# Another plan of steps, activation tables loaded by hand, and the first loads from two queues, in an eight-core macaron kernel

## What was changed

It has four parts. The plan is another one, for all steps, the dummy products and the splits of the chunks among them. Four first loads (constants, router bias, selector, the down weights of layer 0) are issued by ScalarE as its first instructions, and no longer by SyncE. ScalarE loads its activation tables by hand: silu and tanh share one set, exp and log another, and the square root has a third, and the load stands ahead of the step's wait. Two lines of bookkeeping follow the new plan: steps are numbered by TensorE's place, and the count of the router's products is taken ahead of the loop. The diff, with the plan cut to a few lines:

```diff
 PLAN = {
-    "prep0": (3, 25, 6, 8, 11, 12, 15, 24, 36, 29, 43, 51, 53),
-    "mamba0": (124, 130, 133, 136, 138, 141, 143, 145, 148, 151, 155, 157, 160, 172, 183, 175, 180, 186, 191,
-        193, 203, 209, 204, 222),
...
-    "split": (22, 10, 19, 35, 17, 31, 37, 26, 34, 60, 47, 55, 71, 64, 67, 86, 77, 82, 95, 84, 88, 117, 103,
...
-    "warm": (0, 1, 2, 4, 7, 9, 13, 14, 16, 18, 20, 33, 39, 49, 63, 121, 140, 182, 206, 207),
...
-    "late_warm": (689, 690, 691, 692, 693, 698, 699),
+        "prep0": (3, 31, 6, 8, 10, 12, 14, 21, 44, 30, 51, 59, 61),
+        "mamba0": (110, 116, 119, 121, 125, 126, 130, 132, 136, 139, 141, 144, 147, 151, 157, 153,
+        154, 159, 163, 166, 173, 179, 191, 195),
...
+        "split": (19, 15, 17, 24, 20, 22, 39, 28, 35, 52, 40, 46, 160, 53, 62, 172, 57, 64, 177,
...
+        "warm": (0, 1, 2, 4, 7, 9, 11, 13, 16, 18, 37, 47, 115, 192, 196, 199, 203, 204, 216, 219),
+        "late_warm": (186, 303, 687, 693, 696, 702, 849),
...
@@ -276,6 +275,12 @@
     "a_kv": ("dve",), "a_cum": ("pe",), "a_o": ("dve",), "a_t": ("pe", "act"), "a_i": ("pe", "dve")}
 
 
+GATE_TABLE, SCAN_TABLE, ROOT_TABLE = "silu_and_others", "natural_log_exp_and_others", "sqrt_and_others"
+TABLE_OF = {"uh": GATE_TABLE, "rt_a": GATE_TABLE, "m_u": GATE_TABLE, "m_z": GATE_TABLE,
+            "m_sp": SCAN_TABLE, "m_exp": SCAN_TABLE, "m_dt": SCAN_TABLE,
+            "a_mag": ROOT_TABLE}
+
+
 def program_steps():
 
 
@@ -286,7 +291,7 @@
         for s in chain:
             s.at = {e: next(plan) for e in engines_of(s)}
         steps.extend(chain)
-    steps.sort(key=lambda s: min(s.at.values()))
+    steps.sort(key=lambda s: s.at.get("pe", min(s.at.values())))
     number(steps)
     order = {e: sorted((s for s in steps if e in s.at), key=lambda s: s.at[e]) for e in ENGINES}
     flow_banks(order)
@@ -351,6 +356,10 @@
     xt_at, prep_of = {}, {}
     in_at, spec_at, cum_at, t_at = {}, {}, {}, {}
     norms, updates = [], [0] * len(SPAN_STARTS)
+    for s in sorted((s for s in steps if s.kind == "cb"), key=lambda s: min(s.at.values())):
+        s.by_pool = weighs_on_pool(s.b)
+        cbs[s.by_pool] += 1
+        scaled[s.b] = s.by_pool, cbs[s.by_pool]
     for s in steps:
         s.misc, s.mc = banks["misc"], banks["mc"]
         kind = s.kind
@@ -385,10 +394,6 @@
             uses[s.b] = s.buf, s.no + 1
         if kind == "rt_c":
             prep_of[s.call] = s.no
-        if kind == "cb":
-            s.by_pool = weighs_on_pool(s.b)
-            cbs[s.by_pool] += 1
-            scaled[s.b] = s.by_pool, cbs[s.by_pool]
         if kind in ("down", "ye"):
             s.first = s.k == PAIR_ORDER[s.layer][0]
             s.last = s.k == PAIR_ORDER[s.layer][-1]
@@ -632,15 +637,11 @@
                     .then_inc(x_loaded[span], 16)
 
             load_x(0)
-            sp.dma_start(const[:, 0:P + EXPERTS], const_dram[:, 0:P + EXPERTS]).then_inc(const_loaded, 16)
             load_chunk(0)
-            sp.dma_start(router_bias[:, 1, :], bias_dram.partition_broadcast(P)).then_inc(bias_loaded, 16)
             load_chunk(1)
             load_x(1)
             load_chunk(2)
-            sp.dma_start(sel[:, :], sel_dram).then_inc(sel_loaded, 16)
             load_chunk(3)
-            sp.dma_start(w_down[:, 0:down0], down_dram[:, 0:down0]).then_inc(down0_loaded, 16)
 
             for s in steps["sp"]:
                 if s.kind == "w_split":
@@ -871,8 +872,23 @@
 
         @block.scalar
         def _(act):
+            loaded = [None]
+
+            def table(name):
+
+                if loaded[0] != name:
+                    nc.scalar.preload_act_table_set(name)
+                    loaded[0] = name
+
+            act.dma_start(const[:, 0:P + EXPERTS], const_dram[:, 0:P + EXPERTS]).then_inc(const_loaded, 16)
+            act.dma_start(router_bias[:, 1, :], bias_dram.partition_broadcast(P)).then_inc(bias_loaded, 16)
+            act.dma_start(sel[:, :], sel_dram).then_inc(sel_loaded, 16)
+            act.dma_start(w_down[:, 0:down0], down_dram[:, 0:down0]).then_inc(down0_loaded, 16)
+            table(GATE_TABLE)
             for s in steps["act"]:
                 k = s.kind
+                if k in TABLE_OF:
+                    table(TABLE_OF[k])
                 if k == "w_split":
                     hi, lo, staged = chunk(s.t)
                     act.wait_ge(w_loaded[s.t % STAGES], 16 * (s.t // STAGES + 1))
```

More of the change, by code:

```diff
@@ L66 @@
 PLAN = {
[29 rows of a table removed]
-    "split": (22, 10, 19, 35, 17, 31, 37, 26, 34, 60, 47, 55, 71, 64, 67, 86, 77, 82, 95, 84, 88, 117, 103,
-        114, 149, 142, 146, 178, 144, 173, 201, 174, 185, 254, 184, 205, 210, 217, 216, 225,
-        242, 268, 292, 294),
-    "setup": (170, 500, 506, 508, 515, 518),
-    "warm": (0, 1, 2, 4, 7, 9, 13, 14, 16, 18, 20, 33, 39, 49, 63, 121, 140, 182, 206, 207),
-    "spread": (56, 59, 62, 66, 70, 73, 79, 81, 91, 94, 96, 98, 109, 112, 126, 128, 152, 154, 156, 159, 161,
[6 rows of a table removed]
-    "pairs": (23, 41, 27, 48, 61, 74, 40, 45, 52, 58, 68, 87, 46, 54, 57, 69, 76, 92, 65, 75, 72, 78, 85, 100,
[21 rows of a table removed]
-    "late_warm": (689, 690, 691, 692, 693, 698, 699),
[29 rows of a table added]
+        "split": (19, 15, 17, 24, 20, 22, 39, 28, 35, 52, 40, 46, 160, 53, 62, 172, 57, 64, 177,
+        113, 120, 269, 134, 155, 287, 222, 272, 433, 244, 276, 459, 368, 392, 462, 376, 396, 447,
+        468, 530, 551, 536, 573, 557, 594),
+        "setup": (123, 466, 473, 480, 509, 512),
+        "warm": (0, 1, 2, 4, 7, 9, 11, 13, 16, 18, 37, 47, 115, 192, 196, 199, 203, 204, 216, 219),
+        "late_warm": (186, 303, 687, 693, 696, 702, 849),
+        "spread": (63, 66, 70, 73, 76, 78, 82, 85, 87, 89, 94, 96, 101, 103, 114, 117, 140, 143,
[6 rows of a table added]
+        "pairs": (23, 27, 29, 38, 69, 77, 26, 32, 33, 42, 75, 84, 43, 48, 56, 67, 80, 90, 50, 55,
[20 rows of a table added]
 }
```

## The computation

```python
x = x + 0.5 * ffn0(layernorm(x))     # 8 experts, top 2, hidden 192, silu(x W1) * (x W3) -> W2
x = x + mamba(layernorm(x))          # conv of 4 taps, silu, softplus, scan over time with 16 states, gate silu(z)
x = x + 0.5 * ffn0(layernorm(x))
x = x + 0.5 * ffn1(layernorm(x))     # 8 experts, top 2, and one shared expert, hidden 256
x = x + attn(layernorm(x))           # real DFT of q, k, v; bind; cumulative sum over time; unbind
x = x + 0.5 * ffn1(layernorm(x))
```

```python
u = silu(conv(x_in) + conv_b)
dt = softplus(W_dt @ dt_lo + b_dt)
h = h * exp(dt * A) + dt * B * u     # one step of time
y = sum(h * C) + u * D_skip; y = y * silu(z); out = y @ W_out.T
```

## Where the time went without the edit

| what | value |
|---|---|
| time, median of 3 runs | 279.46 us (279.21 to 280.45) |
| span of the profiled execution, slowest core | 280.9 us |
| spans of the 8 cores | 273.8 to 280.9 us |
| PE (TensorE products) busy | 242.8 us, 86% |
| DVE (VectorE) busy | 179.4 us, 64% |
| ACT (ScalarE) busy | 159.7 us, 57% |
| POOL (GpSimd) busy | 138.0 us, 49% |
| DMA queue | 16.27 MB, 19.4% of 16 engines' span |

### Its profile

One profiled execution on the slowest core, in us unless ns is written; L12 is line 12 of the kernel. 1 busy time (PEld: TensorE's weight loads), 2 busy tenths in 40 slices (PEclk: granted clock), 3 DMA queues, 4 the chain that ended last, 5 costly groups with the idle time before them and its releaser, 6 DMA issues.

```text
span 280.9 us, 4654 instructions; the slowest of 8 cores (273.8 to 280.9 us)
## 1 busy us (share of the span) xinstructions
PE 242.8 (86%) x1463; PEld 195.6 (70%) x1463; DVE 179.4 (64%) x474; ACT 159.7 (57%) x324; POOL 138.0 (49%) x124
## 2 busy tenths in 40 slices
PE   8899999916609954989989999999899999999995
PEld 6788887803305422855746999988788898879994
DVE  1476349267998789779996627354497454875331
ACT  3467466996669852686844644461934467434450
POOL 2008564879733695119740264563317606470562
PEclk9979999986985699599999999999999999999999
DMA  3964811272533242123000000000000000000001
GB/s 67 304 141 138 236 47 37 63 265 86 144 85 113 93 122 85 46 75 122 29 1 2 0 2 0 0 2 1 2 0 1 2 0 4 1 0 2 0 4 37
DMA packets 9513, 16.58 MB, mean 59 GB/s; under 512 B 1288, under 2 KB 2832, under 8 KB 9360
## 3 DMA queue, kind: packets, MB, share of 16 engines
q1 hardware_dynamic: 9488, 16.27, 19.4%
HBM read 15.94 MB, written 0.33 MB: 58 GB/s over the span
## 4 chain that ended last, share of the span: by engine, by line
PE 53%; DVE 15%; ACT 12%; issue 10%; POOL 4%; DMA 4%; SPq 1%; DVEq 0%; ACTq 0%; POOLq 0%
PE y L767 14%; PE flow L681 9%; PE flow L682 8%; PE flow L683 8%; DVE decay L1163 6%; PE misc L741 3%; DMA x<-x_dram 3%; PE m_c L816 3%; ACT decay L990 2%; DVE scan L1170 2%; POOL val L1250 2%; ACT xn L883 1%; PE m_c L697 1%; PE misc L798 1%; DMA bc_sb<-bc_dram 1%
## 5 line engine op out<-in xcount | busy, mean ns | idle before, releaser
L1250 POOL TENSOR_TENSOR val<-val,spread_w 128x512 f32<-128x512 f32 x56 | 71.7, 1290 | 78.3 <-ACT spread_w L905 51.0
L681 PE MATMUL flow<-xt_hi,w_hi 128*128 128x256 f32 x240 | 77.1, 321 | 0.7 <-ACT val L913 0.5
L682 PE MATMUL flow<-xt_lo,w_hi 128*128 128x256 f32 x240 | 68.4, 285 | 0.0
L683 PE MATMUL flow<-xt_hi,w_lo 128*128 128x256 f32 x240 | 68.2, 284 | 0.0
L767 PE MATMUL y<-val,w_down 128*128 128x256 f32 x240 | 61.0, 383 | 0.8 <-POOL val L1250 0.6
L1099 DVE TENSOR_TENSOR val<-val,flow 128x512 f32<-128x512 f32 x56 | 38.0, 685 | 31.7 <-PE flow L683 20.6
L681 PEld LDWEIGHTS flow<-xt_hi,w_hi 128*128 128x128 f32 x240 | 46.3, 193 | 5.0 <-DVE xt_lo L1040 1.4
L767 PEld LDWEIGHTS y<-val,w_down 128*128 128x128 f32 x240 | 42.0, 190 | 8.2 <-POOL val L1250 2.2
L913 ACT ACTIVATE val<-flow 128x512 f32<-128x512 f32 x60 | 34.9, 597 | 21.6 <-PE flow L683 14.0
L682 PEld LDWEIGHTS flow<-xt_lo,w_hi 128*128 128x128 f32 x240 | 46.4, 193 | 0.6 <-issue 0.2
L1259 POOL TENSOR_TENSOR scan<-dtu,bc_sb 128x512 f32<-128x512 f32 x32 | 40.0, 1270 | 13.4 <-PE m_c L816 9.7
(11 more groups left out here) (152 smaller groups left out, 306.6 us busy)
## 6 DMA issues: line engine op xcount, KB each, us to landing
bc_sb<-bc_dram SPq DMA_DIRECT2D x32, 256.0 KB, 3.2
stage<-split_dram SPq DMA_DIRECT2D x15, 256.0 KB, 4.6
w_down<-down_dram SPq DMA_DIRECT2D x1, 1152.0 KB, 7.8
w_down<-down_dram SPq DMA_DIRECT2D x1, 768.0 KB, 9.3
sel<-sel_dram SPq DMA_DIRECT2D x1, 288.0 KB, 8.4
stage<-split_dram SPq DMA_DIRECT2D x1, 264.0 KB, 5.6
proj<-proj_dram SPq DMA_DIRECT2D x1, 257.5 KB, 3.8
x<-x_dram SPq DMA_DIRECT2D x2, 128.0 KB, 5.1
```

Source lines behind the costliest of these rows:

```text
L681: nc.tensor.matmul(out, w[0], xs[0], start=True, stop=False)
L682: nc.tensor.matmul(out, w[0], xs[1], start=False, stop=False)
L683: return nc.tensor.matmul(out, w[1], xs[0], start=False, stop=True)
L1250: tt(v, v, spread_of(s), ALU.mult).then_inc(cb_pool, 1)
```

## Timing with the edit

The edit cost 3.7% of the run time.

The changed kernel takes 289.9 us (median, 288.85 to 291.78) against 279.62 us before: 1.0368 times as long, with a 95% interval of 1.0328 to 1.0408. It was forecast to be faster and is 10 us slower.

A forecast was written before the change was run, and what follows sets the result against it. Bound by engines in turn: the scan (VectorE, ScalarE) from 60 to 100 us, TensorE from 150 us. Gains 1 + 2.6 + 0.5 + 1 = 5.1 us, less 0.6 us lost at the start, gave 275.0 us, between 270 and 280.5 us.

The forecast's parts named there:

- from 150 us on TensorE has no idle time to give: From 150 us on: TensorE busy 29.56 us of 30, so only fewer products or an earlier start could help.
- early table loads and the new order of the scan: In the middle: loads issued ahead of the wait and the order of the scan's steps may give 1 us more.
- The second x load goes out 1 us sooner and gains 1 us: At the start: second half of x issued about 1 us sooner, four loads being off SyncE; 1 us for the slowest core.
- The forecast's own way to a slower kernel: ScalarE held, down weights crowding first chunks, start 4 us later, new order leaving TensorE waiting: 282 us; chance of slower 0.13.
- Two table loads on the chain, 2.6 us: First-half softplus, on the chain releasing the scan: one table for exponential and logarithm removes two loads, 2.6 us.
- 0.5 us to the second half of the sequence: Second half of the sequence: same pair of loads dropped, partly hidden, one switch added for its gate; 0.5 us gained.

## Looking back

### Why the prediction was wrong

The forecast was 275.0 us, 4.5 us faster; the changed kernel took 289.9 us against 279.62 us, 10.3 us slower.

**The forecast treated the new order as a source of gain; it is the main loss, 7.0 of the 10.3 us.** It said that from 150 us on TensorE has no idle time to give, so that only fewer products or an earlier start could help there, put no cost on that stage in its sum, and gave 1 us of gain to early table loads and the new order of the scan. In a stage without slack a new order has little to gain and much to lose. With the tables by hand and the two queues, but the old order, the kernel took 282.87 us; with the new order 289.9 us, so the order costs 7.0 us. With the new order up to 176 us and the old one behind it, it took 284.3 us, 5.6 us less than with the new order throughout: most of the loss lies in the attention stage. The traces of all eight cores agree: behind the fourth of the eight feed-forward calls the old order takes 98.5 to 99.0 us, the new one 104.6 to 104.8 us and the mixed one 99.9 to 100.1 us. The largest single piece is one instruction. Right behind the first attention's cumulative sum, TensorE's next product writes the same accumulation bank and waits 2.03 us until VectorE has read the sums. Behind it the granted clock was 0.58 for 4 us, where its two levels are 2.4 and 1.2 GHz, and a product started every 0.21 us in place of every 0.12 us. With this step moved behind two steps of up products that do not use the bank (and its like in the second attention behind one, where it changed nothing), the kernel took 286.9 us, 3.0 us less by medians whose intervals overlap, and the trace shows 2.3 us less in just that stretch. The other 3.9 us of the 6.2 us that the trace shows behind the fourth call are smaller waits all over the stage, which no run separates; the cause is shown for the order of the stage and for the 2.3 us, and open for the rest. The diff shows the place of every step; the forecast did not look which steps of one bank had become neighbours.

**"The second x load goes out 1 us sooner and gains 1 us": it goes out 0.9 us sooner and arrives 2.2 us later.** The issue was taken for the arrival. Once the constants, the selector (288 KB) and the down weights (768 KB) are issued by ScalarE, they no longer queue behind x: they move beside it. In the mean of the eight cores x landed at 9.8 us before and at 12.0 us after, and the down weights at 14.6 and 12.0 us. The statistics on the second half of x started at 9.2 to 10.7 us before and at 11.1 to 12.5 us after, and with the old order the two queues cost 3.3 us (282.87 against 279.53 us), from x and the weight chunks together; how much of it is x alone was not separated. With the new order the cost is open. The Trainium skill says in "DMA: Bandwidth & Descriptors", section "Queues, rings and completion order", that SyncE and ScalarE each have one ring on the same 16 DMA engines, and that each engine takes packets from its rings in turn; the landing times here agree: the load of x, which stood ahead of 1 MB in one queue, took 6.6 us from issue to landing in the mean of the cores and takes 9.8 us now that it shares the engines with that 1 MB. The forecast's own way to a slower kernel, with 282 us, named down weights that crowd out the first weight chunks, so that all starts 4 us later, a ScalarE held up by its four issues, and an order that leaves TensorE waiting in its full stage. The third came true, and was given too small a price. Of the first a part did: the second to fourth chunk landed 0.8 to 1.8 us later in the mean, but the first call of the changed kernel ended at 33.3 to 35.5 us, against 32.7 to 35.6 us before, and so the start was not 4 us late. The second did not: the four issues took 0.43 to 0.45 us each, where that of the down weights had taken 2.52 us, and ScalarE's first normalization began at 5.57 us where it was 5.38 us before on the slowest core.

**"Two table loads on the chain, 2.6 us": gone, and worth nothing in the metric with the old order.** The exponential and the logarithm now run from one table, as the Trainium skill has it in "ScalarE: Activation LUTs", section "Table sets: the hidden batching unit", where one set holds both; the trace has no load between them. With the tables by hand alone the mean span of a core fell by 1.8 us, from 275.7 to 273.9 us, and the first mixer ended at 99.8 to 103.3 us in place of 103.0 to 106.3 us. But the time is that of the slowest of eight cores and stayed at 279.53 against 279.63 us. Behind the first mixer the cores part. In the profiles of that kernel and the kernel before, the next call took 36.6 to 37.5 us on eleven cores and 38.8 to 41.1 us on five. On just these five a small VectorE instruction of the normalization (128x2 elements) took 1.25 us in place of 0.15 us and TensorE waited 4.04 or 4.05 us for the normalization; a GpSimd product had begun 0.03 or 0.04 us before it on these and not on the others. On one of them the clock was 0.50 for 5 us behind that wait. Seven cores of eight were of the first kind before, and four of eight with the tables by hand. The sum took a gain on one core for a gain of the slowest, without a term for this. It also gave 0.5 us to the second half of the sequence, with one switch of tables added by the new order; the old plan with tables by hand has 15 loads and the new plan 17, so the order adds two. What the 0.5 us came to was not measured.

**The transfers of the scan were not in the sum.** Four of eight cores ended the first mixer at 109.3 to 111.2 us and the others at 104.1 to 106.6 us, where all were at 103.0 to 106.3 us before. The new plan holds back the loads of four weight chunks, and with them the projections and 1152 KB of down weights, until the scan's first coefficients are under way, and their longest landing rose from 5.5 to 7.9 us to 10.4 to 12.3 us. With these loads issued as soon as their buffers were free the kernel took 287.6 us, 2.3 us less than the changed one, with intervals that overlap, and the first mixer ended at 105.2 to 108.6 us; so this is a part of the loss and smaller than the cores' lateness suggested.

**VectorE's 12 us more of busy time** (179.4 to 191.7 us with the same instructions) was not foreseen either. Of the convolution's twelve products, four ran beside GpSimd and took 1.48 to 1.51 us, and eight did not and took 0.45 to 0.48 us, as all twelve had before. That is 4.0 of the 12.3 us; the rest is spread over other instructions and was not followed one by one. The Trainium skill, in "SBUF — State Buffer", section "Who interferes with whom", describes a port pair that VectorE and GpSimd share and that one of them holds for a whole instruction; the durations agree with waiting for a GpSimd instruction of 1.28 us or more. What this costs in time was not isolated: it is argued, not shown. The kernel with the new order up to 176 us and the old one behind took 1.4 us more than the one with the old order throughout by the medians, and 3.1 us more by the mean span of a core.

### What to carry to other kernels

When a plan of steps is replaced, look first at the stage where TensorE is full: list the steps that use one bank or buffer and have become neighbours there, because a stall of 2 us can cost nearly as much again in a lowered clock. A transfer given to another queue does not move out of the way of the first one, it moves beside it; count what arrives before a load and not when it is issued. And where the time is that of the slowest of several cores, a shorter chain on a typical core counts only if the cores that come late at the next narrow place get it too.

### What the runs showed of the hardware that was not expected

- TensorE's granted clock fell behind single waits: behind a wait of 2.03 us it was 0.58 over the 4 us that followed, behind one of 4.05 us 0.50 over 5 us, while behind one of 1.59 us at the same place on another core it stayed at 1.00. With the 2.03 us wait cut to gaps of 0.3 and 0.6 us it stayed at 1.00 too. The fall came on all eight cores of the changed kernel, at the end of waits of 2.03 to 2.06 us (from 0.3 us before to 0.8 us after it). The length of a wait alone does not decide: with the new order up to 176 us and the old one behind it, TensorE waited 1.75 us at 193 to 198 us on all eight cores, and with the old order and two queues 2.95 us behind the first mixer on seven, and the clock stayed at 1.00 behind each of these.
- A VectorE instruction on 128x2 elements that took 0.15 us on one core took 1.25 us on another core in the same execution, with a GpSimd product of 1.28 us beside it. Which of the two it took sorts all 24 cores of the three profiled kernels with the old order by the length of the call that follows.
- The same program on eight cores with the same shapes of data splits into two groups at one place: 36.6 to 37.5 us or 38.8 to 41.1 us for the same stretch, and with the new order it does not (36.6 to 36.8 us on all eight).
